# Attention output projection as one float32 matmul per head pair, instead of a three-part fp32r product

## The chip, the cores and the metric

The kernel runs on one core of a Trainium2 chip. The metric is the device time of one execution, in microseconds (us).

## What is computed

A pre-norm transformer block over x of shape (32, 256, 128), all in float32:

```python
def attn(x):                       # 16 heads of 64, x is (b, n, 128)
    h = silu(x @ W1.T + b1) @ W2.T + b2
    q, k, v = split(h @ Wg.T + bg, 3)          # each (b, n, 1024), then by heads
    dots = einsum('bhid,bhjd->bhij', q, k) * 64 ** -0.5
    dots = where(j >= i + 64, -inf, dots)
    out = einsum('bhij,bhjd->bhid', softmax(dots), v)      # -> (b, n, 1024)
    return out @ Wo.T + bo
x = x + attn(layernorm(x))
x = x + gelu(layernorm(x) @ w1 + b1f) @ w2 + b2f           # hidden width 512
```

The change is about `out @ Wo.T`: for each pair of heads, 128 columns of `out` against 128 rows of `Wo.T`, summed over the eight pairs.

## The kernel before

**Tiling.** A group is two sequences, 512 tokens; there are 16 groups. A group has 8 head pairs and 16 slots, one slot for one (pair, sequence). Slot s = 2 * pair + sequence. Each engine runs its own copy of the loop over groups (the first and the last group are written out, the 14 between are a hardware loop) and over the 16 slots, and the order inside a slot is fixed by hand; semaphores tie the engines together.

**A slot on TensorE** (`group`, lines 493 to 517): the scores of slot s (line 459; 12 matmuls on 64 rows each), the values of slot s-3 (line 489; four float32 matmuls, two heads by two key blocks, each two records in the profile), the q or k product of a coming pair, the eight transposes of the probabilities of slot s-2 (line 471), in odd slots an output projection, and in most slots a task of `TASK_B` (a v product, transposes of the normalised x or of y, or a product of the first two layers). Slots 5, 10, 11 and 13 have none.

**Split products.** Most products are computed in three fp32r matmuls from a rounded high part and a remainder of each operand (`split_product`, lines 171 to 175: w_hi by a_hi, w_hi by a_lo, w_lo by a_hi). Whoever makes the operand must also make both parts.

**The output projection before.** ScalarE evacuates the values of one slot with their bias into `o_f32[:, s % 2, :]` (`values_out`, 128x256). GpSimd then makes `o_hi` (line 309) and `o_lo` (line 312) of it (`values_parts`) in the slot after. TensorE multiplies a pair's 512 columns with the split `Wo` in `out_projection`, three fp32r matmuls 128x512, in the slot seven behind the pair's first scores, and adds up all eight pairs in one bank. ScalarE's `projection_out` evacuates the bank to `y` in slot 5, and TensorE transposes `y` in slot 9. The split parts of `Wo` are made on GpSimd at the start, together with those of the feed-forward weights (lines 357 and 360, 2048 columns).

**GpSimd** also normalises the probabilities (line 298), computes the inverse deviations (`inverse_deviations`, lines 287 and 290) and parts of SiLU. **VectorE** makes masked scores and their row maxima, the reciprocals, the low parts, half the copies of transposed probabilities and the layer norms.

**The two ends.** At the start, TensorE is kept running by warm-up matmuls (`keep_warm`, line 522: float32, 128x512, on data of no use), while the first group's operands are made; the second linear layer's first product waits for VectorE's `s_lo`. After the last group the feed-forward part runs over the 16 groups; its first steps are interleaved with the last values and projections. `o_hi` and `o_lo` are used again there, for the split of the GELU output.

Of the kernel before, what the change touches and what calls it, by code (L numbers as in the profile page):

```python
# [32 lines left out]
F32 = mybir.dt.float32  # L33
# [32 lines left out]
def preln_block(nc, x, w1t, w2t, wgt, wot, fw1, fw2, biases, out):  # L66
    ctx = ExitStack()
    with ctx:
        def sb(name, shape, dt=F32):
            return ctx.enter_context(nc.sbuf_tensor(name, shape, dt))  # L70

        def sem(name):
            return ctx.enter_context(nc.semaphore(name))
# [33 lines left out]
        v = sb("v", [P, BLOCKS, HEADS * HEAD_DIM])  # L107
        o_f32 = sb("o_f32", [P, 2, SEQ])

# [46 lines left out]
        pt_ready = [sem("pt0_ready"), sem("pt1_ready")]  # L156
        pv_done, o_hi_ready, o_ready = sem("pv_done"), sem("o_hi_ready"), sem("o_ready")
        o_f32_ready = sem("o_f32_ready")
# [47 lines left out]
        def out_pair(s):  # L206


            if s % 2 == 0:
                return None  # L210
            pair = (s - 7) // 2
            return (0, pair) if pair >= 0 else (-1, pair + PAIRS)
# [54 lines left out]
        def _(pool):  # L267
# [33 lines left out]

            def values_parts(g, s, pair, first):

                p, cols = s // 2 % 2, slice(s % 2 * SEQ, s % 2 * SEQ + SEQ)
                if not (first and s < 4):
                    pool.wait_ge(o_read, pair - 1)
                pool.wait_ge(o_f32_ready, g + 1)
                pool.sem_inc(pool_passed, 1)
                pool.tensor_scalar(o_hi[:, p, cols], o_f32[:, s % 2, :], 1.0, 1.0, ALU.mult,  # L309
                                   ALU.mult).then_inc(o_hi_ready, 1)  # L310
                pool.wait_ge(o_hi_ready, g + 1)
                pool.tensor_tensor(o_lo[:, p, cols], o_f32[:, s % 2, :], o_hi[:, p, cols].bitcast(F32),  # L312
                                   ALU.subtract).then_inc(o_ready, 1)

            def silu_product(it):
# [11 lines left out]
            def group(it, first=False, last=False):  # L327
                for s in range(SLOTS):
                    late = s == SILU_PARTS + 1
                    if not late and not (first and s < 4):  # L330
                        values_parts(it * SLOTS + s - 4, (s - 4) % SLOTS, it * PAIRS + s // 2 - 2, first)
                    if not (first and s == 0):
                        normalise(it * SLOTS + s - 1, (s - 1) % SLOTS)
                    if late:
                        values_parts(it * SLOTS + s - 4, (s - 4) % SLOTS, it * PAIRS + s // 2 - 2, first)
                    if s == SILU_PRODUCT and not last:
                        silu_product(it + 1)
                    if s == SILU_PARTS and not last:
                        silu_parts(it + 1)
                    if s == DEVIATIONS_AT:  # L340
                        inverse_deviations(it + 1, mv_ready, rstd_step, rstd_ready)
                    if s == F_DEVIATIONS_AT and last:
                        inverse_deviations(0, f_mv, f_rstd_step, f_rstd)
# [3 lines left out]
            for n, (a, b) in enumerate(((W_G, W_V), (W_V, W_O))):  # L347
# [8 lines left out]
            pool.wait_ge(wof_in, 48)  # L356
            pool.tensor_scalar(w_hi[:, W_O:N_W], late_raw[:, :], 1.0, 1.0, ALU.mult,
                               ALU.mult).then_inc(wof_hi_ready, 1)
            pool.wait_ge(wof_hi_ready, 1)
            pool.tensor_tensor(w_lo[:, W_O:N_W], late_raw[:, :], w_hi[:, W_O:N_W].bitcast(F32),  # L360
                               ALU.subtract).then_inc(wof_ready, 1)
# [4 lines left out]
            n = GROUPS * SLOTS  # L366
            values_parts(n - 4, SLOTS - 4, GROUPS * PAIRS - 2, False)
            normalise(n - 1, SLOTS - 1)
            for k in (3, 2, 1):
                values_parts(n - k, SLOTS - k, GROUPS * PAIRS - (k + 1) // 2, False)  # L370

# [24 lines left out]
        def _(pe):  # L396
# [41 lines left out]
            def out_projection(it, p, first):  # L438
                pe.wait_ge(o_ready, it * SLOTS + 2 * p + 2)
                if p == 0 and not first:  # L440
                    pe.wait_ge(y_ready, it)
                last = split_product(pe, o_ps[:, :], w_parts(W_O + p * P),
                                     (o_hi[:, p % 2, :], o_lo[:, p % 2, :]), first=p == 0, last=p == PAIRS - 1)
                last.then_inc(o_read, 1)

# [47 lines left out]
            def group(it, first=False, last=False):  # L493
                prev_a, prev = ("q", it, 1), ("v", it, 1)
                for s in range(SLOTS):
# [10 lines left out]
                    if same or not first:  # L506
                        transposes(before, (s - 2) % SLOTS, first and same)
                    if s == 7 and first:
                        pe.wait_ge(wof_ready, 1)
                    if out_pair(s) and not (first and out_pair(s)[0]):  # L510
# [81 lines left out]

            pe.wait_ge(xnt_ready, GROUPS + 1)
            pe.wait_ge(max_done, (end + 1) * SLOTS * 2)
            first_hidden(0)
# [3 lines left out]
            transposes(end, SLOTS - 1, False)  # L599
            out_projection(end, PAIRS - 3, False)  # L600
            values(end, SLOTS - 2, False)
# [18 lines left out]
        def _(act):  # L620
# [42 lines left out]

            def values_out(g, s, first):
                act.wait_ge(pv_done, g + 1)
                if not (first and s < 2):
                    act.wait_ge(o_ready, g - 1)
                identity(o_f32[:, s % 2, :], pv_ps[:, 0:SEQ], B_QKV + 2 * PAIRS + s // 2).then_inc(
                    o_f32_ready, 1)

# [4 lines left out]
            def group(it, first=False, last=False):  # L675
                for s in range(SLOTS):
                    g = it * SLOTS + s
                    if not (first and s == 0):
                        exponentials(g - 1, (s - 1) % SLOTS, first)
                    if not (first and s < 3):  # L680
                        values_out(g - 3, (s - 3) % SLOTS, first)
                    kind, ahead, i = task_a(s)
                    if not (last and ahead):
                        evacuate((kind, it + ahead, i))
                    if not (first and s < 2):
                        probs_t_out(g - 2, (s - 2) % SLOTS, first)
                    if s == 5 and not first:
                        projection_out(it - 1)
                    b_task = TASK_B.get(s)
                    if present(b_task, first, last):  # L690
                        evacuate((b_task[0], it + b_task[1], b_task[2]))
# [73 lines left out]
            probs_t_out(n - 2, SLOTS - 2, False)  # L765
            values_out(n - 3, SLOTS - 3, False)
            f_xnt_out(1, 1)
            probs_t_out(n - 1, SLOTS - 1, False)
            values_out(n - 2, SLOTS - 2, False)
            f_gelu(0, 0)  # L770
            values_out(n - 1, SLOTS - 1, False)
            f_gelu(0, 1)
# [243 lines left out]
```

## Time and profile before

| | |
|---|---|
| Median of 3 runs | 1291.99 us (1291.91 to 1292.42) |
| The profiled execution | 1289.1 us, its span 1287.3 us |
| TensorE (matmuls) busy | 1253.4 us, 97% of the span |
| ScalarE busy | 1053.8 us, 82% |
| VectorE busy | 1007.1 us, 78% |
| GpSimd busy | 876.7 us, 68% |
| Mean granted TensorE clock | 0.995 |
| One group in the loop | 71.0 us |
| Feed-forward part | from about 1174 us to the end |

The span is the time from the first to the last instruction of one profiled execution; the time of the execution lies 1.8 us above it. Busy shares are means over the whole span, and a matmul's record is longer than the distance to the next one's start, since matmuls overlap in the pipeline. What a matmul costs in a stream is therefore read from the starts of two neighbours.

### The profile page before, as it was taken

What the parts mean: (1) busy time and instruction counts of PE and PEld (TensorE: products, weight loads), DVE (VectorE), ACT (ScalarE), POOL (GpSimd) and SP (SyncE); (2) the same over time, 40 slices, a digit from 0 to 9 for tenths busy, and PEclk for the clock granted to TensorE, in tenths of its full rate; (3) what the DMA queues carried; (4) which work ended last, traced back from release to release, by engine and by line L of the source; (5) the groups of instructions that cost most, each with busy time, mean ns of one, the idle gap of its engine ahead of it and who ended that gap; (6) DMA issues with size and microseconds to landing.
All of it is one profiled execution on the core that took longest, in us unless ns stands there. A gap on an engine that the chain in (4) does not pass through costs nothing.

```text
span 1287.3 us, 33461 instructions
## 1 busy us (share of the span) xinstructions
PE 1253.4 (97%) x9460; PEld 922.8 (72%) x9460; DVE 1007.1 (78%) x3685; ACT 1053.8 (82%) x3159; POOL 876.7 (68%) x1692
## 2 busy tenths in 40 slices
PE   5999999999999999999999999999999999998998
PEld 2777777777777777777777777777777777775776
DVE  6877878787878778787878787787878787776996
ACT  2888888888888888888888888888888888886886
POOL 5576767667676767677676767676776767675563
PEclk8999999999999999999999999999999999999999
DMA  7000000000000000000000000000000000000111
GB/s 216 2 2 2 2 1 0 1 0 1 0 1 0 0 1 0 1 0 1 0 1 0 1 1 0 1 0 1 0 1 0 1 1 0 2 2 1 41 41 50
DMA packets 12419, 12.10 MB, mean 9 GB/s; under 512 B 544, under 2 KB 10016, under 8 KB 12192
## 3 DMA queue, kind: packets, MB, share of 16 engines
q1 hardware_dynamic: 12320, 11.16, 2.9%
q14 instruction: 83, 0.68, 0.2%
q8 instruction: 16, 0.26, 0.1%
HBM read 6.96 MB, written 4.19 MB: 9 GB/s over the span
## 4 chain that ended last, share of the span: by engine, by line
PE 89%; DVE 8%; issue 2%; ACT 0%; POOL 0%; DMA 0%; DVEq 0%; POOLq 0%; ACTq 0%
PE bank L489 18%; PE bank L459 18%; PE bank L471 17%; PE bank L173 14%; PE bank L175 10%; PE bank L174 10%; DVE xn L805 2%; DVE o_lo L787 1%; DVE stats L793 1%; DVE x_all L951 1%; PE bank L413 1%; DVE s_lo L787 1%; PE bank L435 1%; DVE xnt_lo L787 0%; DVE work L817 0%
## 5 line engine op out<-in xcount | busy, mean ns | idle before, releaser
L298 POOL TENSOR_SCALAR work<-work,inv_sum 128x192 f32<-128x192 f32 (+1 forms) x1024 | 446.3, 455 | 315.5 <-DVE inv_sum L829 315.4
L631 ACT ACTIVATE work<-work,neg_max 128x192 f32<-128x192 f32 (+1 forms) x1024 | 480.7, 475 | 0.0
L817 DVE CUSTOM_DVE_ANT_0 work<-bank,mask 128x192 f32<-128x192 f32 (+1 forms) x1024 | 335.6, 384 | 94.9 <-PE bank L459 75.4
L471 PE MATMUL bank<-ident,work 128*128 128x128 f32 x2048 | 265.2, 272 | 1.6 <-POOL work L298 1.4
L471 PEld LDWEIGHTS bank<-ident,work 128*128 128x128 f32 x2048 | 238.6, 140 | 37.7 <-POOL work L298 2.8
L489 PE MATMUL bank<-work,v 128*64 128x256 f32 (+1 forms) x2048 | 250.3, 365 | 7.6 <-issue 7.4
L312 POOL TENSOR_TENSOR o_lo<-o_f,o_hi 128x256 fp32r<-128x256 f32 x256 | 189.7, 741 | 21.3
L631 ACT ACTIVATION_READ_ACCUMULATOR work<-work,neg_max 128x1 f32 x1024 | 196.6, 192 | 0.0
L489 PEld LDWEIGHTS bank<-work,v 128*64 128x64 f32 x2048 | 126.2, 136 | 80.1 <-issue 11.9
L459 PE MATMUL bank<-k_hi,q_hi 64*128 64x192 f32 (+1 forms) x1024 | 168.5, 326 | 0.2 <-DVE row_max L817 0.2
L869 DVE COPY work<-bank 128x448 f32<-128x448 f32 x256 | 157.4, 615 | 1.8 <-PE bank L471 1.8
L459 PEld LDWEIGHTS bank<-k_hi,q_hi 64*128 64x128 f32 x1024 | 96.7, 185 | 83.9 <-issue 82.4
L646 ACT COPY v<-bank 128x512 f32<-128x512 f32 x128 | 75.2, 588 | 87.8 <-PE bank L175 87.8
L788 DVE SCALAR_TENSOR_TENSOR q_lo<-bank,bias,q_hi 128x512 fp32r<-128x512 f32 x128 | 95.7, 748 | 65.1 <-ACT q_hi L622 64.9
L622 ACT ACTIVATE o_f<-bank,bias 128x256 f32<-128x256 f32 x256 | 118.3, 462 | 31.3 <-PE bank L489 30.7
L459 PE MATMUL bank<-k_lo,q_hi 64*128 64x192 f32 (+1 forms) x1024 | 142.7, 275 | 0.0
L459 PE MATMUL bank<-k_hi,q_lo 64*128 64x192 f32 (+1 forms) x1024 | 142.7, 274 | 0.0
L788 DVE SCALAR_TENSOR_TENSOR k_lo<-bank,bias,k_hi 128x512 fp32r<-128x512 f32 x128 | 96.0, 750 | 58.6 <-ACT k_hi L622 57.5
L662 ACT COPY work<-bank 128x448 f32<-128x448 f32 x256 | 134.1, 524 | 1.7 <-PE bank L471 1.5
L173 PE MATMUL bank<-h_hi,w_hi 128*128 128x512 f32 x256 | 127.9, 500 | 0.3 <-DVE q_lo L788 0.2
L309 POOL TENSOR_SCALAR o_hi<-o_f 128x256 fp32r<-128x256 f32 x256 | 104.1, 406 | 6.1 <-ACT o_f L622 2.5
L622 ACT ACTIVATE k_hi<-bank,bias 128x512 fp32r<-128x512 f32 x128 | 87.2, 681 | 22.4 <-PE bank L175 22.4
(103 smaller groups left out, 2236.1 us busy)
## 6 DMA issues: line engine op xcount, KB each, us to landing
out<-x_all SPq DMA_DIRECT2D x16, 256.0 KB, 2.3
work<-in_wgt SPq DMA_DIRECT2D x1, 1536.0 KB, 6.6
x_all<-in_x SPq DMA_DIRECT2D x2, 256.0 KB, 4.9
late_raw<-in_wot SPq DMA_DIRECT2D x1, 512.0 KB, 7.7
late_raw<-in_fw SPq DMA_DIRECT2D x2, 256.0 KB, 7.8
work<-in_w1t SPq DMA_DIRECT2D x1, 64.0 KB, 2.5
work<-in_w2t SPq DMA_DIRECT2D x1, 64.0 KB, 2.9
bias<-in_biases SPq DMA_DIRECT2D x1, 16.0 KB, 2.6
```

Of the source, the lines that this page charges most:

```text
L173: eng.matmul(out_ap, w[0], a[0], start=first, stop=False)
L298: last = pool.tensor_scalar(a, a, inv_sum[:, s % 4, 2 * hd + i:2 * hd + i + 1], 1.0, ALU.mult, ALU.mult)
L312: pool.tensor_tensor(o_lo[:, p, cols], o_f32[:, s % 2, :], o_hi[:, p, cols].bitcast(F32), ALU.subtract).then_inc(o_ready, 1)
L459: last = pe.matmul(s_ps[hd][:, M_OFF[i]:M_OFF[i] + KEYS[i]], q[head, p % 2, queries], k[head, p % 2, keys], start=n == 0, stop=n == 2)
L471: last = pe.transpose(t_ps[hd][:, SEQ * n + P * i:SEQ * n + P * (i + 1)], probs[:, s % 4, hd, SEQ * i + P * j:SEQ * i + P * (j + 1)], iden ...
L489: last = pe.matmul(dst, v[:, 2 * b + j, head:head + HEAD_DIM], src, start=j == 0, stop=j == 1)
L622: return act.activation(dst, src, ACT.Identity, bias=bias[:, col:col + 1])
L631: last = act.activation(a, a, ACT.Exp, bias=neg_max[:, s % 4, n:n + 1], scale=SCALE, accum_out=row_sum[:, s % 4, n:n + 1])
L662: act.copy(probs_t[:, s % 2, 0, PT_FROM:], t_ps[0][:, PT_FROM:]).then_inc(pt_ready[0], 1)
L788: return dve.scalar_tensor_tensor(out=dst, in0=src, scalar=bias[:, col:col + 1], in1=hi.bitcast(F32), op0=ALU.add, op1=ALU.subtract)
L817: last = dve.tensor_tensor_reduce(out=probs[:, s % 4, hd, SEQ * i:SEQ * i + KEYS[i]], in0=s_ps[hd][:, M_OFF[i]:M_OFF[i] + KEYS[i]], in1=ma ...
L869: dve.tensor_copy(probs_t[:, s % 2, 1, PT_FROM:], t_ps[1][:, PT_FROM:]).then_inc(pt_ready[1], 1)
```

## The change

The values' output is written as whole float32 pairs: `o_f32` becomes two buffers of 512 columns, one per pair in turn. GpSimd's `values_parts` goes away, and with it the semaphores `o_hi_ready` and `o_ready`. The weights `Wo` stay as loaded (`wo_f32`, a view of `late_raw`), and GpSimd splits only the 1024 columns of the feed-forward weights. TensorE does one float32 matmul per pair. The projection comes five slots behind the pair's first scores, `y` is evacuated in slot 4, and the tail holds two projections instead of three.

```diff
-        o_f32 = sb("o_f32", [P, 2, SEQ])
+        o_f32 = sb("o_f32", [P, 2, GROUP])
+        wo_f32 = late_raw[:, 0:W_F1 - W_O]
...
-            pair = (s - 7) // 2
+            pair = (s - 5) // 2
...
-            def values_parts(g, s, pair, first):
...
-                pool.tensor_scalar(o_hi[:, p, cols], o_f32[:, s % 2, :], 1.0, 1.0, ALU.mult,
-                                   ALU.mult).then_inc(o_hi_ready, 1)
-                pool.wait_ge(o_hi_ready, g + 1)
-                pool.tensor_tensor(o_lo[:, p, cols], o_f32[:, s % 2, :], o_hi[:, p, cols].bitcast(F32),
-                                   ALU.subtract).then_inc(o_ready, 1)
...
             pool.wait_ge(wof_in, 48)
-            pool.tensor_scalar(w_hi[:, W_O:N_W], late_raw[:, :], 1.0, 1.0, ALU.mult,
+            pool.tensor_scalar(w_hi[:, W_F1:N_W], late_raw[:, W_F1 - W_O:], 1.0, 1.0, ALU.mult,
                                ALU.mult).then_inc(wof_hi_ready, 1)
             pool.wait_ge(wof_hi_ready, 1)
-            pool.tensor_tensor(w_lo[:, W_O:N_W], late_raw[:, :], w_hi[:, W_O:N_W].bitcast(F32),
+            pool.tensor_tensor(w_lo[:, W_F1:N_W], late_raw[:, W_F1 - W_O:], w_hi[:, W_F1:N_W].bitcast(F32),
                                ALU.subtract).then_inc(wof_ready, 1)
...
             n = GROUPS * SLOTS
-            values_parts(n - 4, SLOTS - 4, GROUPS * PAIRS - 2, False)
             normalise(n - 1, SLOTS - 1)
-            for k in (3, 2, 1):
-                values_parts(n - k, SLOTS - k, GROUPS * PAIRS - (k + 1) // 2, False)
...
             def out_projection(it, p, first):
-                pe.wait_ge(o_ready, it * SLOTS + 2 * p + 2)
+                pe.wait_ge(o_f32_ready, it * SLOTS + 2 * p + 2)
                 if p == 0 and not first:
                     pe.wait_ge(y_ready, it)
-                last = split_product(pe, o_ps[:, :], w_parts(W_O + p * P),
-                                     (o_hi[:, p % 2, :], o_lo[:, p % 2, :]), first=p == 0, last=p == PAIRS - 1)
-                last.then_inc(o_read, 1)
+                pe.matmul(o_ps[:, :], wo_f32[:, p * P:(p + 1) * P], o_f32[:, p % 2, :], start=p == 0,
+                          stop=p == PAIRS - 1).then_inc(o_read, 1)
...
-                    if s == 7 and first:
-                        pe.wait_ge(wof_ready, 1)
+                    if s == 5 and first:
+                        pe.wait_ge(wof_in, 48)
...
             pe.wait_ge(xnt_ready, GROUPS + 1)
+            pe.wait_ge(wof_ready, 1)
...
             transposes(end, SLOTS - 1, False)
-            out_projection(end, PAIRS - 3, False)
             values(end, SLOTS - 2, False)
...
-            def values_out(g, s, first):
+            def values_out(g, s, pair, first):
                 act.wait_ge(pv_done, g + 1)
-                if not (first and s < 2):
-                    act.wait_ge(o_ready, g - 1)
-                identity(o_f32[:, s % 2, :], pv_ps[:, 0:SEQ], B_QKV + 2 * PAIRS + s // 2).then_inc(
-                    o_f32_ready, 1)
+                if not (first and s < 4):
+                    act.wait_ge(o_read, pair - 1)
+                identity(o_f32[:, s // 2 % 2, s % 2 * SEQ:s % 2 * SEQ + SEQ], pv_ps[:, 0:SEQ],
+                         B_QKV + 2 * PAIRS + s // 2).then_inc(o_f32_ready, 1)
...
-                    if s == 5 and not first:
+                    if s == 4 and not first:
                         projection_out(it - 1)
```

## Rows read from the trace of the kernel before

**Rows 1.** The page: busy time; groups: line, operation, count, busy, mean ns.

```profile
PE 1253.4 (97%) x9460; PEld 922.8 (72%) x9460; DVE 1007.1 (78%) x3685; ACT 1053.8 (82%) x3159; POOL 876.7 (68%) x1692
...
L312 POOL TENSOR_TENSOR o_lo<-o_f,o_hi 128x256 fp32r<-128x256 f32 x256 | 189.7, 741 | 21.3
...
L309 POOL TENSOR_SCALAR o_hi<-o_f 128x256 fp32r<-128x256 f32 x256 | 104.1, 406 | 6.1 <-ACT o_f L622 2.5
```

**Rows 2.** Waits of TensorE, 60 to 1150 us: total, times, longest.

```profile
PE bank L489 <- issue: 6.5, 17, 0.4
```

**Rows 3.** Windows, one group: length, busy per engine (records), clock, DMA.

```profile
574.87:645.88 71.01, 70.63 (x560) 52.14 (x560) 55.84 (x214) 59.80 (x189) 50.13 (x102) 1.00 0.00 1
```

**Rows 4.** Timeline, TensorE, slots 11 and 15: start, us, operation [idle before].

```profile
574.87 0.98 PE L489 MATMUL bank<-work,v 128*64 128x256 f32 x8 [0.38 <-issue]
575.78 0.50 PE L173 MATMUL bank<-h_hi,w_hi 128*128 128x512 f32 x1
...
577.37 0.48 PE L173 MATMUL bank<-o_hi,w_hi 128*128 128x512 f32 x1
...
578.25 0.36 PE L459 MATMUL bank<-k_hi,q_hi 64*128 64x192 f32 x2
...
594.43 0.48 PE L173 MATMUL bank<-o_hi,w_hi 128*128 128x512 f32 x1
594.75 0.39 PE L174 MATMUL bank<-o_lo,w_hi 128*128 128x512 f32 x1
594.98 0.40 PE L175 MATMUL bank<-o_hi,w_lo 128*128 128x512 f32 x1
595.21 0.40 PE L173 MATMUL bank<-w_hi,h_hi 128*128 128x512 f32 x1
```

**Rows 5.** Timeline, TensorE, warm-up.

```profile
11.25 5.31 PE L522 MATMUL bank<-x_all,ident 128*128 128x512 f32 x12
```

**Rows 6.** Timeline, TensorE weight loads, slot 11.

```profile
577.46 0.19 PEld L174 LDWEIGHTS bank<-o_lo,w_hi 128*128 128x128 f32 x1
```

**Rows 7.** Timeline, the tail: VectorE, TensorE, GpSimd, ScalarE.

```profile
1156.33 0.17 DVE L824 TENSOR_SCALAR neg_max<-row_max 128x4 f32<-128x4 f32 x1
...
1159.14 0.59 DVE L824 TENSOR_SCALAR neg_max<-row_max 128x4 f32<-128x4 f32 x1
...
1167.38 0.38 DVE L798 BATCH_NORM_AGGREGATE mean_var<-stats 128x2 f32<-128x6 f32 x4 [0.15 <-DVE stats L793]
...
1174.14 2.46 DVE L805 TENSOR_SCALAR xn<-x_all,mean_var,rstd 128x128 f32<-128x128 f32 x4 [5.87 <-POOL rstd L290]
1176.53 0.68 DVE L787 TENSOR_TENSOR o_lo<-z,o_hi 128x512 fp32r<-128x512 f32 x1
...
1161.82 1.09 PE L471 MATMUL bank<-ident,work 128*128 128x128 f32 x8 [1.44 <-POOL work L298]
...
1173.09 1.02 POOL L290 TENSOR_TENSOR rstd<-var_eps,minus_half 128x4 f32<-128x4 f32 x1
...
1173.82 0.69 ACT L622 ACTIVATE y<-bank,bias 128x512 f32<-128x512 f32 x1 [0.77 <-PE bank L175]
```

**Rows 8.** Timeline, ScalarE, slot 10.

```profile
571.89 0.47 ACT L622 ACTIVATE o_f<-bank,bias 128x256 f32<-128x256 f32 x1 [0.85 <-PE bank L489]
```

**Rows 9.** Timeline, the start: VectorE, GpSimd, TensorE.

```profile
20.46 0.87 DVE L919 TENSOR_TENSOR z<-z,e 128x256 f32<-128x256 f32 x1
21.25 5.05 DVE L787 TENSOR_TENSOR s_lo<-z,s_hi 128x256 fp32r<-128x256 f32 x2
...
25.89 0.41 DVE L787 TENSOR_TENSOR s_lo<-z,s_hi 128x256 fp32r<-128x256 f32 x1
...
19.16 1.90 POOL L357 TENSOR_SCALAR w_hi<-late_raw 128x2048 fp32r<-128x2048 f32 x1
...
21.14 4.54 POOL L360 TENSOR_TENSOR w_lo<-late_raw,w_hi 128x2048 fp32r<-128x2048 f32 x1
...
26.35 0.80 PE L173 MATMUL bank<-s_hi,w_hi 128*128 128x512 f32 x1 [9.79 <-DVE s_lo L787]
```

More of the change, by code:

```diff
@@ L156, in preln_block @@
         pt_ready = [sem("pt0_ready"), sem("pt1_ready")]
-        pv_done, o_hi_ready, o_ready = sem("pv_done"), sem("o_hi_ready"), sem("o_ready")
+        pv_done = sem("pv_done")
         o_f32_ready = sem("o_f32_ready")
@@ L300, in normalise @@
                 last.then_inc(norm_done, 1)
-            def values_parts(g, s, pair, first):
[L304 to L308, printed above, removed]
-                pool.tensor_scalar(o_hi[:, p, cols], o_f32[:, s % 2, :], 1.0, 1.0, ALU.mult,
-                                   ALU.mult).then_inc(o_hi_ready, 1)
-                pool.wait_ge(o_hi_ready, g + 1)
-                pool.tensor_tensor(o_lo[:, p, cols], o_f32[:, s % 2, :], o_hi[:, p, cols].bitcast(F32),
-                                   ALU.subtract).then_inc(o_ready, 1)
             def silu_product(it):
@@ L328, in group @@
                 for s in range(SLOTS):
-                    late = s == SILU_PARTS + 1
-                    if not late and not (first and s < 4):
-                        values_parts(it * SLOTS + s - 4, (s - 4) % SLOTS, it * PAIRS + s // 2 - 2, first)
                     if not (first and s == 0):
                         normalise(it * SLOTS + s - 1, (s - 1) % SLOTS)
-                    if late:
-                        values_parts(it * SLOTS + s - 4, (s - 4) % SLOTS, it * PAIRS + s // 2 - 2, first)
                     if s == SILU_PRODUCT and not last:
@@ L680, in group @@
                     if not (first and s < 3):
-                        values_out(g - 3, (s - 3) % SLOTS, first)
+                        values_out(g - 3, (s - 3) % SLOTS, it * PAIRS + (s - 3) // 2, first)
                     kind, ahead, i = task_a(s)
@@ L765, in _ @@
             probs_t_out(n - 2, SLOTS - 2, False)
-            values_out(n - 3, SLOTS - 3, False)
+            values_out(n - 3, SLOTS - 3, GROUPS * PAIRS - 2, False)
             f_xnt_out(1, 1)
             probs_t_out(n - 1, SLOTS - 1, False)
-            values_out(n - 2, SLOTS - 2, False)
+            values_out(n - 2, SLOTS - 2, GROUPS * PAIRS - 1, False)
             f_gelu(0, 0)
-            values_out(n - 1, SLOTS - 1, False)
+            values_out(n - 1, SLOTS - 1, GROUPS * PAIRS - 1, False)
             f_gelu(0, 1)
```

## The prediction

> **What bounds the kernel now.** I read the page first: TensorE is busy 97% of the span [rows 1]. A busy TensorE need not be the bound, since its records overlap, so I read its waits next: between 60 and 1150 us it waited 6.5 us in all, 17 times, always at the values' matmul [rows 2]. The windows agree: one group takes 71.01 us, in which TensorE is busy 70.63, VectorE 55.84, ScalarE 59.80, GpSimd 50.13 us, at full clock [rows 3]. So in the loop every TensorE nanosecond added is a nanosecond of the group, and work taken from another engine is worth nothing. The two ends differ. At the start TensorE waits for VectorE, which works beside GpSimd, and in the tail VectorE waits for GpSimd; the timelines of both stretches, read last, stand with their terms below. The change touches all three stretches.
>
> **The projection itself.** Removed per pair: three fp32r matmuls 128x512. Added: one float32 matmul of that shape. I price both by the distance from start to start, not by duration (0.39 to 0.48 us each, of which the pipeline overlaps part). In slot 15, with a product behind it, the old one starts its matmuls at 594.43, 594.75 and 594.98, and the next product starts at 595.21: 0.32 + 0.23 + 0.23 = 0.78 us. In slot 11, with scores behind it, from 577.37 to 578.25: 0.88 us [rows 4]. A matmul inside a stream of products costs 0.23, three of them 0.70 at most. So there are two surcharges: 0.09 on the first matmul after the transposes and 0.10 on scores that follow (they use half of the rows). With transposes behind it (slots 3 and 9) I take the first setting.
>
> The new matmul has its twin in the trace: the warm-up matmuls of line 522 are float32, 128x128 by 128x512. Each shows as two records. Twelve records, six matmuls, took 5.31 us, the last record itself 0.59: (5.31 - 0.59) / 11 = 0.429 per record, 0.858 us per matmul [rows 5]. I take that and leave both surcharges, since what is ahead and behind is the same. Against 0.70 that is +0.158 us per pair in every setting.
>
> Bounds of that term. Below: the longer first record absorbs its surcharge, +0.07. Above: the weight load of 0.19 us [rows 6] is exposed whole before the first record (0.10 more), and what is behind pays some 0.07 more for the switch back: +0.33. No row shows float32 behind transposes; the nearest, the train of line 522, shows no surcharge inside a stream. I keep 0.158, because transposes (float32) and products (fp32r) already alternate at 0.09.
>
> A rule of the Trainium skill would price it otherwise. In this trace weight loads do lie under matmuls: the old projection's second load starts at 577.46 [rows 6] while its first matmul, on the same 128 rows, runs from 577.37 [rows 4]. The Trainium skill, "TensorE: Matmul & The Clock Gate", in the part on packing small matmuls, says that a load overlaps a running matmul only when the row group differs. By that rule both forms would pay all their loads and the +0.158 would vanish (third rival); the trace disagrees.
>
> Count: 16 groups x 8 = 128 pairs. In the last group the projection of slot 15 lies where TensorE waits 1.44 us for GpSimd [rows 7]; there it is free, and would cost 0.16 if that stall were gone. The last two pairs are in the tail, below. 125 x 0.158 = **+19.8 us**.
>
> **The slot.** The projection comes one slot pair earlier. In slot 11 it needs the values of slot 7, which ScalarE evacuated by 571.89 + 0.47 = 572.36 [rows 8]; TensorE gets there at 577.37, 5.0 us later. Everything on TensorE is queued behind that wait, but it is long met. ScalarE's new wait on o_read asks for a projection two slots back, met too; the k or q evacuation is queued behind it. The evacuation of y (0.69 us) moves on ScalarE from slot 5, where it waited for the projection of its own slot, to slot 4, where the projection of slot 3 is done; there it stands ahead of the evacuation of m1, whose reader on VectorE comes a slot later, and the next pair 0, which waits for y, is a slot away. The wait for the late weights is met: GpSimd, which waits for all three transfers, starts on them at 19.16 [rows 9], and the first projection comes after 50 us. No DMA is added or moved. All of this: 0.
>
> **Work taken from GpSimd in the loop.** 256 x (0.41 + 0.74) = 294 us of 877 [rows 1]. The cover is TensorE's own busy time: 0. The gap of 0.38 us ahead of the values of slot 11, once a group [rows 4], I read as the wait for the copies of the transposed probabilities, not for GpSimd; it stays.
>
> **The start.** GpSimd rounds all 2048 late columns in 1.90 us from 19.16 and subtracts for 4.54 us from 21.14. VectorE's two subtractions of 256 columns took 5.05 us from 21.25, of which the second, after GpSimd's end, only 0.41; the product behind them, which TensorE has waited for 9.79 us, starts at 26.35 [rows 9]. With 1024 columns GpSimd needs 0.95 and 2.27 us, and is done at about 22.5. Then VectorE's multiplication at 20.46 is the one that stands still, until 22.5; it, ScalarE's rounding and the subtraction follow, each some 0.4 us with 0.1 between them, and the product starts at about 23.85: **-2.5 us** (bounds -1.5 and -3.2, the latter the whole work saved, 6.44 / 2).
> The subtraction's stall ends 0.3 us after GpSimd's pass. The Trainium skill, "SBUF — State Buffer", on the shared port pair, says that of a VectorE operation with two SBUF inputs and a GpSimd operation the one that starts first holds the pair to its end. By that rule the sum is the same and its cause is named.
>
> **The tail.** (1) VectorE's neg_max at 1159.14 took 0.59 us, at 1156.33 0.17; TensorE's next step hangs on it. I put that down to GpSimd's o_lo beside it: -0.4. (2) The projection of pair 5 no longer stands in the tail (0.8 to 0.9 us), but a VectorE copy soon is late instead; I count -0.7 up to the last values, then +0.32 for two projections. The evacuation of y moves from 1173.82 to about 1173.4. (3) GpSimd's rstd at 1173.09 stood behind the split of the last values, though its moments were ready at 1167.38 + 0.38. It comes 4 us or more earlier, and VectorE's normalisation, at 1174.14 after 5.87 us idle, drops out of the chain. The first subtraction of the feed-forward part then waits for y and its rounding, 1173.4 + 0.6 + 0.6 = 1174.6 instead of 1176.53: -1.9 for (2) and (3). With (1) -2.3; I take **-2.2 us** (bounds -0.5, if a ScalarE or TensorE step is late next, and -3.5) [rows 7]. The feed-forward part itself is unchanged.
>
> **Sum.** +19.8 - 2.5 - 2.2 = +15.1 us on the profiled execution's 1289.1 us (span 1287.3): 1304.2. The median of the runs is 1292.0, 2.9 above it: **1307 us**, 1.2% more.
>
> **Rivals.**
> - *The switch costs more* (+0.33 per pair): 41 - 4.7 on 1292: 1328 us. For it: scores pay 0.10 for a change of shape. Against: float32 transposes and products alternate at 0.09. Chance 0.10.
> - *The surcharge is absorbed* (+0.07): 8.9 - 4.7: 1296 us. Chance 0.08.
> - *Loads are not hidden*: old 3 x (0.23 + 0.19) = 1.26, new 2 x (0.43 + 0.19) = 1.24, the loop stays as it is and the ends give 4.7: 1287 us. Against it: the old form is seen at 0.78, and rows 5 are 0.429 apart with a load each. Chance 0.02. It is the rule of the Trainium skill named above.
> - *Faster*: float32 runs at the values' rate. They stream 2 x (256 + 192) = 896 columns in 575.78 - 574.87 = 0.91 us, 1.02 ns a column [rows 4]; 512 columns would be 0.52 us, -0.18 per pair, -22.5 - 4.7: 1265 us. The kernel gets faster if the matmul costs less than 0.74 us (0.70 + 4.7 / 125). Against it: the values of two heads go to different output partitions and may run side by side, and rows 5 show 0.858 for this very shape. Chance 0.04.
> - *The gap in slot 11 closes*, VectorE being freed from GpSimd's interference: -6.5 us, 1300.5. Chance 0.06.
>
> **How the numbers follow.** The forecast has 0.70. The lower surcharge with the bounds of the ends, and half the way to the dear switch, give 1297 to 1320. Outside lie the dear switch, the faster case, the unhidden loads and half of the absorbed case: 0.10 + 0.04 + 0.02 + 0.04 = 0.20. A measurement of this kernel can tell about 0.2%, 2.6 us, from no change. Slower by more: 0.90; within it, a mild form of the absorbed case: 0.04; faster: 0.06.
>
> **What would show it.** In the profile after: a group of 72.3 us; two records per projection 0.43 apart, 0.95 us to a product behind it, 1.04 to scores; TensorE's waits in the loop still 6.5 us and none for ScalarE's o_f; the first product of the second layer at about 23.9 us; rstd of the tail ahead of the last values' evacuation, and the first subtraction of the feed-forward part right behind ScalarE's rounding. The forecast is wrong if the distance is not 0.95, if odd slots show a wait for ScalarE, or if the ends give nothing back.

## The result, and the profile after

The changed kernel takes 1305.49 us (median of 4 runs, 1304.59 to 1305.82), the kernel before, beside it, 1291.95 us (1291.12 to 1292.42): a ratio of 1.0104, 95% interval 1.0087 to 1.0122. It is slower by 13.5 us. The forecast was 1307.0 us in a range of 1297 to 1320. The profiled execution of the changed kernel took 1305.2 us with a span of 1303.4 us, 16.1 us more than that of before in both.

The page after: busy time by engine, and the group of the new projection (line, operation, count, busy, mean ns).

```profile
PE 1274.0 (98%) x9332; PEld 898.5 (69%) x9332; DVE 976.4 (75%) x3685; ACT 1054.1 (81%) x3159; POOL 585.6 (45%) x1180
...
L422 PE MATMUL bank<-o_f,late_raw 128*128 128x512 f32 x256 | 131.1, 594 | 0.0
```

TensorE is still busy nearly all the time (98%), GpSimd lost a third of its work (876.7 to 585.6 us), and its loss bought nothing for the engine that bounds the loop. TensorE's waits from 60 to 1165 us, total, times, longest, and the window of one group:

```profile
PE bank L468 <- issue: 6.4, 17, 0.4
```

```profile
582.65:654.94 72.29, 71.91 (x551) 50.63 (x551) 54.16 (x214) 59.84 (x189) 32.13 (x70) 1.00 0.00 1
```

The wait is that of [rows 2], and no wait on ScalarE's o_f has come up. The second row holds the answer of the loop: a group (from one gap in slot 11 to the next, as in [rows 3]) takes 72.29 us for 71.01, of which the forecast said 72.3.

TensorE's timeline after, in slot 11 (scores behind the projection), slot 15 (a product behind it) and slot 3 (transposes behind it): start, us, operation.

```profile
584.36 1.04 PE L450 MATMUL bank<-ident,work 128*128 128x128 f32 x8
585.23 1.02 PE L422 MATMUL bank<-o_f,late_raw 128*128 128x512 f32 x2
586.19 0.36 PE L438 MATMUL bank<-k_hi,q_hi 64*128 64x192 f32 x2
...
601.74 1.03 PE L450 MATMUL bank<-ident,work 128*128 128x128 f32 x8
602.61 1.02 PE L422 MATMUL bank<-o_f,late_raw 128*128 128x512 f32 x2
603.07 0.79 PE L174 MATMUL bank<-w_hi,h_hi 128*128 128x512 f32 x1
603.70 0.40 PE L175 MATMUL bank<-w_lo,h_hi 128*128 128x512 f32 x1
...
620.55 1.03 PE L450 MATMUL bank<-ident,work 128*128 128x128 f32 x8
621.42 1.02 PE L422 MATMUL bank<-o_f,late_raw 128*128 128x512 f32 x2
622.28 0.60 PE L393 MATMUL bank<-ident,xn 128*128 128x128 f32 x4
```

And the rows of before that complete [rows 4], from the start of the slot's transposes:

```profile
576.58 1.03 PE L471 MATMUL bank<-ident,work 128*128 128x128 f32 x8
...
593.64 1.03 PE L471 MATMUL bank<-ident,work 128*128 128x128 f32 x8
...
595.45 0.39 PE L174 MATMUL bank<-w_lo,h_hi 128*128 128x512 f32 x1
...
612.13 1.03 PE L471 MATMUL bank<-ident,work 128*128 128x128 f32 x8
...
613.71 0.60 PE L413 MATMUL bank<-ident,xn 128*128 128x128 f32 x4
```

From the start of the transposes to the next work: slot 11 1.83 us (584.36 to 586.19) against 1.67 (576.58 to 578.25); slot 15 to the next product's second matmul 1.96 (601.74 to 603.70) against 1.81; slot 3 1.73 (620.55 to 622.28) against 1.58. That is +0.16, +0.15 and +0.15. The surcharge of the first matmul now shows ahead of its start (0.87 from transposes to projection, where 0.79 stood before), and the product behind it is recorded early and long (0.79 us): read such distances over the whole block, not from one record to the next.

The start after (VectorE, GpSimd, TensorE), and the first scores of before:

```profile
20.92 2.45 DVE L898 TENSOR_TENSOR z<-z,e 128x256 f32<-128x256 f32 x1
23.30 0.97 DVE L766 TENSOR_TENSOR s_lo<-z,s_hi 128x256 fp32r<-128x256 f32 x2
...
20.75 2.34 POOL L343 TENSOR_TENSOR w_lo<-late_raw,w_hi 128x1024 fp32r<-128x1024 f32 x1
...
24.32 0.80 PE L174 MATMUL bank<-s_hi,w_hi 128*128 128x512 f32 x1 [8.26 <-DVE s_lo L766]
...
31.59 0.35 PE L438 MATMUL bank<-k_hi,q_hi 64*128 64x192 f32 x2
```

```profile
33.33 0.35 PE L459 MATMUL bank<-k_hi,q_hi 64*128 64x192 f32 x2
```

The tail after (VectorE, TensorE, GpSimd, ScalarE), and the last gap of [rows 2] before, which stands in slot 13 of the last group:

```profile
1177.41 0.17 DVE L803 TENSOR_SCALAR neg_max<-row_max 128x4 f32<-128x4 f32 x1
...
1192.61 0.69 DVE L766 TENSOR_TENSOR o_lo<-z,o_hi 128x512 fp32r<-128x512 f32 x1 [4.36 <-ACT o_hi L712]
...
1169.29 0.98 PE L468 MATMUL bank<-work,v 128*64 128x256 f32 x8 [0.38 <-issue]
...
1179.65 1.09 PE L450 MATMUL bank<-ident,work 128*128 128x128 f32 x8 [0.86 <-POOL work L299]
...
1186.08 1.02 POOL L291 TENSOR_TENSOR rstd<-var_eps,minus_half 128x4 f32<-128x4 f32 x1
...
1191.38 0.69 ACT L601 ACTIVATE y<-bank,bias 128x512 f32<-128x512 f32 x1 [1.08 <-PE bank L422]
```

```profile
1151.18 0.98 PE L489 MATMUL bank<-work,v 128*64 128x256 f32 x8 [0.38 <-issue]
```

With these landmarks the 16.1 us fall into three stretches and a rest that is alike in both:

| stretch | landmarks, before | after | difference |
|---|---|---|---|
| start | first scores at 33.33 | 31.59 | -1.74 |
| loop | gap in slot 13 of the last group, 1151.18 | 1169.29 | +19.85 behind the start's -1.74 |
| tail | first subtraction of the feed-forward part 1176.53 | 1192.61 | -2.03 |
| rest | end of the span 1287.3 | 1303.4 | 0.0 |

Because of the earlier slot the stretch called loop holds one projection more after than before (124 for 123), and the tail one less. The gaps in slot 11 of the first group stand at 77.67 before and 76.51 after. From there to the landmark of the last group lie 121 projections in both kernels, and it takes 1073.51 and 1092.78 us: +19.27, 0.159 per projection. The other 0.58 us are in the first group, ahead of that gap, where three projections stand for two.

### The profile page after: what moved, and what is told of

Read it like the earlier page. It is cut to its first block, busy times and chain, and to the rows that moved or that the text cites. A ratio compares the mean times of both kernels' runs of the same rounds, so it can differ in the third digit from the quotient of the medians.

```text
span 1303.4 us, 32295 instructions
## 1 busy us (share of the span) xinstructions
PE 1274.0 (98%) x9332; PEld 898.5 (69%) x9332; DVE 976.4 (75%) x3685; ACT 1054.1 (81%) x3159; POOL 585.6 (45%) x1180
## 4 chain that ended last, share of the span: by engine, by line
PE 90%; DVE 7%; issue 2%; DMA 1%; ACT 0%; POOL 0%; DVEq 0%; SPq 0%; POOLq 0%; ACTq 0%
PE bank L468 18%; PE bank L438 17%; PE bank L450 17%; PE bank L174 12%; PE bank L422 8%; PE bank L175 8%; PE bank L176 8%; DVE xn L784 2%; DVE o_lo L766 1%; DVE x_all L930 1%; DVE stats L772 1%; DMA work<-in_wgt 1%; PE bank L393 1%; PE bank L415 1%; DVE xnt_lo L766 0%
## 5 line engine op out<-in xcount | busy, mean ns | idle before, releaser
L610 ACT ACTIVATION_READ_ACCUMULATOR work<-work,neg_max 128x1 f32 x1024 | 199.4, 195 | 0.0
L422 PE MATMUL bank<-o_f,late_raw 128*128 128x512 f32 x256 | 131.1, 594 | 0.0
L175 PE MATMUL bank<-h_lo,w_hi 128*128 128x512 f32 x256 | 101.8, 398 | 0.0
```

What stands on the lines that cost most here:

```text
L175: eng.matmul(out_ap, w[0], a[1], start=False, stop=False)
L422: pe.matmul(o_ps[:, :], wo_f32[:, p * P:(p + 1) * P], o_f32[:, p % 2, :], start=p == 0, stop=p == PAIRS - 1).then_inc(o_read, 1)
L610: last = act.activation(a, a, ACT.Exp, bias=neg_max[:, s % 4, n:n + 1], scale=SCALE, accum_out=row_sum[:, s % 4, n:n + 1])
```

## Experiments

The kernel before ran beside these ten at 1290.9, 1291.6 and 1291.8 us; the changed kernel's 1305.49 us is the one of the result above. Differences of 2 to 3 us are no larger than what separates executions of one kernel (1290.3 to 1293.4 us for the kernel before), so landmarks of the profiled executions stand beside them.

**1. The changed kernel in slot seven, two buffers.**

```diff
-            pair = (s - 5) // 2
+            pair = (s - 7) // 2
...
+            out_projection(end, PAIRS - 3, False)
...
-                    if s == 4 and not first:
+                    if s == 5 and not first:
```

> The changed kernel with its placement undone: the float32 projection stands seven slots behind the pair's first scores again, y is evacuated in slot 5, and the tail holds three projections. Theory (the slot is worth nothing, the whole loop cost is the matmul): a group of 72.3 us as with slot five, no wait on ScalarE's o_f, the loop unchanged; the tail may lose up to 0.7 us, so 1305.5 to 1306.5 us. Rival (the earlier slot hides a wait or makes one): the group differs from 72.31 by more than 0.1 us, which would be over 1.6 us in the total.

Measured: 1504.5 us (ratio 1.1658, 1.1639 to 1.1678), 199 us more than with slot five. The theory fell, and with it my reading of the slot as worth nothing. The rival had the kind right, a wait made by the slot, but I had not expected its size. The waits (engine, line, for whom: us in total, times, longest):

```profile
ACT o_f L602 <- PE bank L422: 272.1, 125, 3.2
PE bank L468 <- DVE work L849: 97.2, 70, 1.7
```

ScalarE's evacuation of the next values waits for a projection 125 times, 272 us in all. In one slot TensorE's projection starts at 606.44 and the evacuation only at 607.56, and behind it on ScalarE stand the copy of q or k and the transposed probabilities, for which TensorE then waits. TensorE's granted clock fell too, in short stretches between 76 and 1166 us; its mean is 0.984 in this profile. With two pair buffers the values of pair q may be written once the projection of pair q-2 is done; in slot seven that projection is issued in the very slot in which ScalarE wants to write, behind the transposes.

**2. Slot seven, four buffers.** The same kernel with the wait relaxed by what two more buffers allow.

```diff
-        o_f32 = sb("o_f32", [P, 2, GROUP])
+        o_f32 = sb("o_f32", [P, 4, GROUP])
...
-                if not (first and s < 4):
-                    act.wait_ge(o_read, pair - 1)
+                if not (first and s < 8):
+                    act.wait_ge(o_read, pair - 3)
```

> Slot seven once more, but with four pair buffers for the values instead of two, and ScalarE's wait on o_read relaxed by two pairs. Slot seven with two buffers took 1504 us. Theory (what it lost is the wait of ScalarE's evacuation for the projection two pairs back, which at slot seven is issued only in the same slot; the place itself costs nothing): group 72.3 us again, no wait of ScalarE's o_f for the projection, 1305 to 1307 us. Rival (the late projection or the evacuation of y in slot 5 stalls by itself): well over 1310 us, with a wait on another line.

Measured: 1305.8 us (ratio 1.0106, 1.0089 to 1.0123), a group of 72.3 us. Of ScalarE's waits before the values' evacuation, the one on the projection is gone:

```profile
ACT o_f L602 <- PE bank L468: 34.9, 63, 1.0
```

So the place by itself costs next to nothing, and the first run's 199 us were the buffer. By landmarks slot seven is 0.4 us dearer than slot five: its stretch called loop is 0.36 us shorter (31.00 to 1168.34, for 31.59 to 1169.29), and its tail, with one projection more, 0.74 us longer (1168.34 to 1192.40, for 23.32 us). Slot five is what lets two buffers do.

**3. The late split whole again.** The changed kernel; GpSimd splits Wo too, unused.

```diff
-            pool.tensor_scalar(w_hi[:, W_F1:N_W], late_raw[:, W_F1 - W_O:], 1.0, 1.0, ALU.mult,
+            pool.tensor_scalar(w_hi[:, W_O:N_W], late_raw[:, :], 1.0, 1.0, ALU.mult,
```

> The changed kernel, but GpSimd again rounds and subtracts all 2048 late columns at the start; the part of Wo is not used. Theory (VectorE's small operations stand still beside GpSimd's pass): the first product of the second layer starts some 2.0 us later, at about 26.3 us, the first scores 1.7 us later, and the total is 1307.2 us. Rival (the start's gain came from elsewhere, or is given back before the loop is TensorE-bound): the first scores no later than 32 us, the total 1305.5.

Measured: 1307.6 us (1.013, 1.0113 to 1.0147), 2.1 us above the changed kernel. VectorE and TensorE at its start:

```profile
21.05 0.86 DVE L898 TENSOR_TENSOR z<-z,e 128x256 f32<-128x256 f32 x1
21.83 5.05 DVE L766 TENSOR_TENSOR s_lo<-z,s_hi 128x256 fp32r<-128x256 f32 x2
...
26.93 0.79 PE L174 MATMUL bank<-s_hi,w_hi 128*128 128x512 f32 x1 [11.06 <-DVE s_lo L766]
```

From the start of the multiplication to the first product: 5.88 us, as in [rows 9] (5.89), against 3.40 after. The theory holds, in place and size: the first scores stand at 34.04, 2.45 us behind those of the changed kernel, and of that 2.29 is left at the first subtraction of the tail (1194.90 for 1192.61).

**4. The values still split.** The changed kernel; GpSimd makes o_hi and o_lo of all values as before, from the new buffers, and ScalarE waits for it before it overwrites them. Nobody reads them in the attention part.

```diff
+            def values_parts(g, s):
+                pool.wait_ge(o_f32_ready, g + 1)
...
+                    act.wait_ge(o_ready, g - 3)
```

> The changed kernel, but GpSimd still makes o_hi and o_lo of every slot's values, which nothing reads before the feed-forward part. Theory (in the loop GpSimd's work is free, in the tail its result stands behind the split): group 72.3 us; in the tail neg_max is long again and rstd comes behind the last values' split, so the first subtraction of the feed-forward part is 1.5 to 2 us later: 1307.2 us. Rival (freeing GpSimd bought something in the loop through VectorE): the group is longer than 72.31 by 0.1 us or more, over 1307.5 in total.

Measured: 1308.1 us (1.0135, 1.0118 to 1.0152), 2.6 us above the changed kernel; two of its groups take 72.26 and 72.32 us, and the 14 between 76.33 and 1088.41 us 72.29 on average. The tail (VectorE, GpSimd):

```profile
1177.06 0.58 DVE L824 TENSOR_SCALAR neg_max<-row_max 128x4 f32<-128x4 f32 x1
...
1191.47 2.61 DVE L805 TENSOR_SCALAR xn<-x_all,mean_var,rstd 128x128 f32<-128x128 f32 x4 [5.29 <-POOL rstd L291]
1194.00 0.68 DVE L787 TENSOR_TENSOR o_lo<-z,o_hi 128x512 fp32r<-128x512 f32 x1
...
1190.41 1.02 POOL L291 TENSOR_TENSOR rstd<-var_eps,minus_half 128x4 f32<-128x4 f32 x1
```

All three marks of [rows 7] are back: neg_max at 0.58 us where the changed kernel has 0.17, rstd as late as 1190.41 behind the split of the last values, VectorE idle 5.29 us for it, where the changed kernel has 1.02. 294 us of GpSimd work cost nothing in the loop, and the little of it that lies in the tail costs 1.75 us up to the first subtraction: from the gap in slot 13 (1168.93) 25.07 us, for 23.32. The rest of the profiled execution is 1.0 us longer than that of the changed kernel; there the clock was at its lower level from 1194.8 to 1198.2. The split need not be the cause, since the profile of experiment 2, without it, has such a stretch from 1194.7.

**5. The projection twice.** The changed kernel with each projection matmul issued twice; the output counts the projection double.

```diff
+                pe.matmul(o_ps[:, :], wo_f32[:, p * P:(p + 1) * P], o_f32[:, p % 2, :], start=False,
+                          stop=p == PAIRS - 1).then_inc(o_read, 1)
```

> The changed kernel with each float32 projection matmul issued twice into the same bank, so the output counts the projection double. It prices a float32 matmul 128x512 behind another one in this stream. Theory (0.858 us per matmul, no surcharge between two of them, all of it on the path): +0.858 x 127 = +109 us, 1414 us, group 79.2 us. Rival (each float32 matmul pays a surcharge of its own of 0.09 to 0.19 us): +120 to +133 us, group 79.9 to 80.7 us. Rival (part of a float32 matmul hides elsewhere): below +105 us.

Measured: 1412.5 us in one run, +107.0. The two projections of one pair:

```profile
634.59 1.02 PE L422 MATMUL bank<-o_f,late_raw 128*128 128x512 f32 x2
635.45 1.02 PE L424 MATMUL bank<-o_f,late_raw 128*128 128x512 f32 x2
```

The second projection starts 0.86 us behind the first. The gaps in slot 11 stand at 632.00 and 711.10: a group of 79.1 us, 6.8 more than 72.3, 0.85 us per matmul. There is no surcharge between two float32 matmuls, and in the loop all of each is on the path. The total grew by 2 us less than the expected 109; where these 2 us are stays open.

**6. The projection ahead of the transposes.** The changed kernel with the two steps of the slot exchanged.

> The changed kernel with the projection issued ahead of the slot's transposes instead of behind them; nothing left out. It tests the two surcharges. Theory (0.09 us belongs to whatever long load follows the transposes, not to float32): the projection starts 0.23 us behind the last product matmul, the transposes follow it without a gap, and the 0.09 us moves to the next product in slots 1, 7 and 15, vanishes in slots 3 and 9, and turns into the 0.18 us of scores behind transposes in the others: a group of 72.1 us, 1302 to 1303 us. Rival 1 (the surcharge sticks to the float32 matmul): 72.3 us and 1305.5. Rival 2 (the transposes 0.86 us later make the copies late, and the values of the next slot wait): group above 72.5 us, 1309 us or more.

Measured: 1313.7 us (1.0175, 1.0158 to 1.0192), 8.2 us slower than the changed kernel. TensorE:

```profile
604.87 1.02 PE L422 MATMUL bank<-o_f,late_raw 128*128 128x512 f32 x2
605.73 1.04 PE L450 MATMUL bank<-ident,work 128*128 128x128 f32 x8
606.52 0.48 PE L174 MATMUL bank<-w_hi,h_hi 128*128 128x512 f32 x1
...
613.17 0.98 PE L468 MATMUL bank<-work,v 128*64 128x256 f32 x8 [0.53 <-DVE work L848]
...
625.16 1.03 PE L450 MATMUL bank<-ident,work 128*128 128x128 f32 x8
626.03 0.60 PE L393 MATMUL bank<-ident,xn 128*128 128x128 f32 x4
```

The first part of the theory holds: the projection starts 0.23 us behind the last matmul of the product, and the transposes 0.86 us behind the projection, with no surcharge on either. But in slot 3 the gain does not come, because 0.87 us now lie between the starts of the two sets of transposes, and the rest was eaten by rival 2: 13 times, once in each of 13 groups, the values wait for VectorE's copy of the transposed probabilities, 0.53 to 0.78 us, and 7.9 us in all. Groups of 72.88 and 73.17 us less these waits (0.53 and 0.78) are 72.35 and 72.39: locally the exchange is worth nothing. The transposes have to come early for the copies behind them; the projection has time.

**7. The kernel before, its late split behind s_lo.** Only one wait is added.

```diff
+            pool.wait_ge(s_ready, 1)
             pool.wait_ge(wof_in, 48)
```

> The kernel before with one wait more: GpSimd starts the split of the late weights only when VectorE's s_lo is done. Theory (the gain at the start has nothing to do with the projection, only with GpSimd's pass beside VectorE's small operations): the first product of the second layer starts at about 22 us instead of 26.35, some 4 us earlier, and the total is 1288 us. Rival (GpSimd's pass, now beside the h, k and q low parts, stalls those instead): the first scores not earlier than 32.5 us, total 1291 us or more.

Measured: 1286.5 us (0.996, 0.9946 to 0.9975), 5.1 us faster than before. The profiled executions show less of it: the first scores stand at 30.01 for 33.33, 3.3 us earlier, and the first subtraction of the tail at 1173.57 for 1176.53, 3.0 us earlier. The other 2 us lie in no place that a profile shows; the five executions of this kernel had a mean granted clock of 0.995 to 0.998, the 14 of the kernel before beside them 0.992 to 0.994.

```profile
20.92 0.43 DVE L920 TENSOR_TENSOR z<-z,e 128x256 f32<-128x256 f32 x1
21.27 0.98 DVE L788 TENSOR_TENSOR s_lo<-z,s_hi 128x256 fp32r<-128x256 f32 x2
...
22.30 0.79 PE L173 MATMUL bank<-s_hi,w_hi 128*128 128x512 f32 x1 [6.42 <-DVE s_lo L788]
```

The multiplication lasts 0.43 us and the two subtractions 0.98 together; the first product starts 1.38 us after the multiplication's start, at 22.30. GpSimd's split then runs from 22.34 to 28.9 beside VectorE's h and k parts, which last 0.75 us as ever: these read one operand from PSUM, the stalled ones read both from SBUF. The Trainium skill, "SBUF — State Buffer", on the shared port pair, names that condition, two SBUF inputs against a GpSimd operation that reads SBUF, and the stalls seen here on the multiplication and the subtractions obey it. It names a second one, a VectorE operation in a two-port mode, which tensor_scalar can enter. neg_max is a tensor_scalar with one input of 4 columns; that it stalls for this reason is not shown, as no trace tells the mode.

**8. The kernel before, GpSimd's order in the tail.**

```diff
-            values_parts(n - 4, SLOTS - 4, GROUPS * PAIRS - 2, False)
             normalise(n - 1, SLOTS - 1)
-            for k in (3, 2, 1):
+            values_parts(n - 4, SLOTS - 4, GROUPS * PAIRS - 2, False)
+            values_parts(n - 3, SLOTS - 3, GROUPS * PAIRS - 2, False)
+            inverse_deviations(1, f_mv, f_rstd_step, f_rstd)
+            for k in (2, 1):
```

> The kernel before with only GpSimd's order in the tail changed: the normalisation of the last slot ahead of the split of slot 12's values, and the feed-forward part's second inverse deviations ahead of the split of slots 14 and 15. Theory (the tail's gain of the change is the rstd that no longer stands behind the values' split, and neg_max without GpSimd beside it): neg_max 0.17 us, VectorE's normalisation before 1171 us, the first subtraction of the feed-forward part 1.5 us earlier: 1290.5 us. Rival (the gain needs the projection that left the tail): no gain, 1292 us.

Measured: 1289.3 us over 10 runs (0.9983, 0.9973 to 0.9992), 2.3 us faster. The tail (VectorE, ScalarE):

```profile
1170.94 1.71 DVE L806 TENSOR_SCALAR xn<-x_all,mean_var,rstd 128x128 f32<-128x128 f32 x4 [1.02 <-POOL rstd L290]
1176.70 0.71 DVE L788 TENSOR_TENSOR o_lo<-z,o_hi 128x512 fp32r<-128x512 f32 x1 [4.05 <-ACT o_hi L734]
...
1175.47 0.69 ACT L623 ACTIVATE y<-bank,bias 128x512 f32<-128x512 f32 x1 [0.77 <-PE bank L175]
```

rstd is early, the normalisation too, and the first subtraction starts 1.23 us behind the evacuation of y, where it was 2.71 before. That is 1.5 us without any change to the projection. The profiled execution as a whole is no shorter than that of before (1289.15 for 1289.1 us), because it lost 1.3 us ahead of the first scores (34.64 for 33.33). 1.0 us of that lies behind the first product, where this edit changes nothing and the clock stayed at its lower level until 32.2 instead of 29.2 (window: length, busy per engine, then the clock; before, it is 1.00 there):

```profile
30.00:32.00 2.00, 2.00 (x6) 1.61 (x6) 0.00 (x0) 0.37 (x1) 0.00 (x0) 0.50 0.00 0
```

One mark of the expectation missed: neg_max is still 0.59 us long. The o_lo beside it is that of slot 11, which this edit did not move.

**9. Both on the kernel before.** Experiments 7 and 8 together.

> Both edits on the kernel before: the late split behind s_lo, and the tail's order. Theory (the two ends add up, the loop with three fp32r matmuls stays at 71.0 us a group): 1286.5 us, faster than both kernels. Rival (one takes the other's place or the loop absorbs them): 1288 us or more.

Measured: 1284.1 us (0.9943, 0.9927 to 0.9960), 7.5 us faster than before and 21 us faster than the changed kernel: 5.1 and 2.3 add up. In the profiles 5.3 us of it are placed: the first subtraction of the tail starts at 1171.23 for 1176.53. It is the best kernel of the study, and it keeps the three fp32r matmuls.

**10. The changed kernel, its late split behind s_lo.** The edit of experiment 7.

> The changed kernel with the late split behind s_lo. Theory (the small operations of VectorE then meet no GpSimd pass at all, while the change alone still leaves the multiplication 2.45 us long): the first product of the second layer at about 22.3 us instead of 24.32, total 1303.5 us. Rival (GpSimd's later pass stalls VectorE's next low parts): 1305.5 us.

Measured: 1302.8 us (1.009, 1.0073 to 1.0107), 2.7 us below the changed kernel; the first product starts at 22.04 us, the first scores at 29.34 (2.25 earlier), and the first subtraction of the tail at 1190.11 (2.50 earlier).

## Why the prediction was right, and where it was not

- *TensorE bounds the loop; work taken from others is worth nothing.* Right: a group went from 71.01 to 72.29 us, and giving GpSimd its 294 us back (experiment 4) left it there.
- *0.858 us per float32 matmul, from the warm-up rows.* Right: 0.86 from one projection to the next in experiment 5, and 0.85 by the group.
- *+0.158 us per pair in all settings, both surcharges kept.* Right within 0.01: +0.16, +0.15 and +0.15 by three blocks, 0.159 over 121 projections. My mark for it in the profile was wrong: I wrote 0.95 us from the projection to a product behind it, and called the forecast wrong if it was not so. The records show 0.46 (602.61 to 603.07), since the product is recorded early, and the surcharge of 0.09 stands ahead of the projection. The mark was ill-chosen; the block as a whole bears out the price. Neither bound of this term came true.
- *The loop +19.8 us.* Measured +19.85 by the landmarks, but the agreement is in part luck, since the two do not count the same. The sum had 125 projections at +0.158. The measured stretch has 123 at +0.159 (19.6) and one whole projection more, in the first group. The sum took that projection out of the tail, at -0.7, and put it in nowhere: a term put at nothing without a reason. It turned out cheap, about 0.26 us instead of the 0.86 of a matmul (the 0.58 of the first group less 2 x 0.159), as TensorE's waits there shrank from 0.9 us before to 0.2 after.
- *The slot: 0.* The number is right for slot five. What I had not seen is how near the edge it stands. I named the wait on o_read as met, which it is, but took it for slack of the design in general; one slot pair later it costs 199 us (experiments 1 and 2).
- *The start: -2.5 us.* From the multiplication to the first product the change saves 5.89 - 3.40 = 2.49 us. The whole start gave 1.74: in that execution the multiplication began 0.46 us later (20.92 for 20.46), because ScalarE's rounding of the weights waited 0.87 us for a transfer, and 0.29 more went where the clock was at its lower level. The term's size on the path was off by 0.8 us for these reasons. They belong to the execution rather than to the change: in the profiles of experiments 2, 4, 5 and 6, whose start is the changed kernel's, the way from the multiplication to the first scores took 10.36 to 10.39 us, where it took 10.67 in the profile of the changed kernel and 12.87 in that of before.
- *The tail: -2.2 us.* Measured -2.03. By landmarks: from the gap to the last transposes that wait 10.64 to 10.36 us (-0.28, the shorter neg_max less what one more 0.16 costs there); from there to y 12.00 to 11.73 (-0.27, where I had counted about -0.4 for one projection less and two dearer ones); from y to the first subtraction 2.71 to 1.23 (-1.48). The neg_max stall comes with GpSimd's o_lo (0.17 after, 0.58 in experiment 4), and 1.5 us belong to the order (experiment 8).
- *The sum: +15.1 us.* The profiled executions differ by 16.1; the medians by 13.5. The step that missed by most is the last one, where I added the 2.9 us by which the profiled execution of before lay below its median. The one of after lies 0.3 below its own, so the offset is a property of a run and not of the kernel; 1304.2, without it, would have been as near (1.3 below for 1.5 above). What made that execution 2.9 us faster stays open, but the record points to the clock. Its mean granted clock was 0.995; 26 of the 28 executions of the kernel before that ran beside the experiments had 0.992 to 0.994 and took 1290.3 to 1293.4 us. The other two had 0.995 as well and took 1291.50 and 1291.75, so the mean alone does not decide. Experiment 8 shows how large one such difference is: 1.0 us where the lower level lasted 3 us longer at the start.
- *Rivals.* The dear switch and the absorbed surcharge are out by the +0.15 to 0.16. The rate of the values (0.52 us) is out by 0.86. The gap in slot 11 stays at 0.38 us, once per group, 6.4 us in all with those of the last group. Loads are hidden: the Trainium skill, "TensorE: Matmul & The Clock Gate", has loads overlap a running matmul only with another row group; here two float32 matmuls of the same rows, each with two loads of 0.19 us, are 0.86 apart, and the trace goes against it.

## What to carry to other kernels

Where one engine never waits, price a change by the distance between starts on that engine, whole block against whole block, and take the new operation's price from any place in the trace where it already runs, even a warm-up. Relief of another engine is worth something only at the two ends, and there it may be had without the change: both gains of this one came from GpSimd's order and could be taken alone, for 7.5 us by the medians, of which the profiles place 5.3. When a consumer is moved, look for the buffer it frees: its slot and the number of buffers are one decision.

## What the runs showed of the hardware

- A float32 matmul 128x512 takes 0.86 us in a stream (experiment 5) against at most 0.70 for three fp32r matmuls of that shape (0.23 each in slot 15, [rows 4]): replacing a three-part product by one float32 product loses 0.16 us on TensorE.
- The clock can fall in a tail. In the profile of experiment 9 TensorE was busy 0.63 of the 2 us from 1170, and the granted clock then went to its lower level for some 3 us (windows: length, busy per engine, then the clock).

```profile
1170.00:1172.00 2.00, 0.63 (x4) 0.42 (x4) 0.77 (x2) 1.99 (x4) 1.31 (x2) 1.00 0.00 0
1172.00:1174.00 2.00, 1.74 (x5) 1.19 (x6) 2.00 (x5) 1.51 (x3) 0.00 (x0) 0.80 0.00 0
1174.00:1176.00 2.00, 2.00 (x6) 1.52 (x6) 0.91 (x7) 0.00 (x0) 0.66 (x2) 0.50 0.03 8
```

  Products there are 0.43 us apart instead of 0.23, and VectorE idles 3.37 us instead of 1.81 ahead of the step that follows; in the profile of the kernel before, with as little work in the same place (0.63 us of the 2 from 1174 and 0.65 of the next 2), the clock stayed at 1.00. The profiles of experiments 2, 4 and 7 have such a stretch too, from 1194.7, 1194.8 and 1174.1. That execution took 1286.8 us, the other three 1283.6 to 1284.4.
- A VectorE operation of 4 columns took 0.58 us for 0.17 beside a GpSimd subtraction, and one of 256 columns 4.7 us beside a long one, where the like one behind it took 0.41 ([rows 9]).
